# First stage of a graph kernel: 97 consecutive nodes per partition, edges packed ahead of weights, two blocks gathered ahead of the branch

**Profiler page.** One profiled execution on the slowest core, in us unless ns is written; L12 is line 12 of the kernel. 1 busy time (PEld: TensorE's weight loads), 2 busy tenths in 40 slices (PEclk: granted clock), 3 DMA queues, 4 the chain that ended last, 5 costly groups with the idle time before them and its releaser, 6 DMA issues. The chain is left out here.

```text
span 6347.7 us, 103885 instructions
## 1 busy us (share of the span) xinstructions
PE 4780.8 (75%) x19579; PEld 2479.4 (39%) x19579; DVE 2983.7 (47%) x8410; ACT 1530.0 (24%) x5109; POOL 4533.0 (71%) x4756
## 2 busy tenths in 40 slices
PE   6577777777777777887878888886777777777776
PEld 5333333333333353444444444443333333333333
DVE  6566666666666664333333333334444444444443
ACT  3222222222222241111111111111222222222222
POOL 1477777777777747777777777776777777777775
PEclk9788888888888858888888888887888888888888
DMA  8444444444444464444444444443444444444443
GB/s 215 114 131 133 132 132 131 132 133 130 131 133 133 133 191 122 123 126 124 125 125 123 125 123 125 125 124 104 131 131 131 132 129 132 130 132 130 132 131 107
DMA packets 495258, 832.58 MB, mean 131 GB/s; under 512 B 170774, under 2 KB 334947, under 8 KB 495203
## 3 DMA queue, kind: packets, MB, share of 16 engines
q0 software_dynamic: 226480, 627.90, 34.8%
q1 hardware_dynamic: 224304, 165.11, 9.4%
q10 hardware_dynamic: 44418, 38.94, 2.0%
HBM read 773.37 MB, written 58.13 MB: 131 GB/s over the span
## 5 line engine op out<-in xcount | busy, mean ns | idle before, releaser
L692 POOL DMA_INDIRECT work<-table,idx x4689 | 4454.2, 950 | 1598.3 <-issue 1275.3
L1061 PE MATMUL wide<-work,hots 128*64 128x256 f32 (+1 forms) x9378 | 2931.7, 467 | 780.5 <-DMA work<-table,idx 558.7
L1061 PEld LDWEIGHTS wide<-work,hots 128*64 128x64 f32 x9378 | 1432.3, 164 | 2007.1 <-issue 1464.5
L1687 DVE TENSOR_TENSOR sums<-sums,wide 128x128 f32 x782 | 225.5, 288 | 2044.8 <-PE wide L1077 1903.1
L795 ACT ACTIVATE group_sums<-wide 64x256 f32<-64x256 f32 (+1 forms) x1173 | 444.6, 379 | 1930.7 <-PE wide L1066 1920.2
L1066 PE MATMUL wide<-heads 64*64 64x256 f32 (+1 forms) x2346 | 877.5, 459 | 0.0
L1674 DVE TENSOR_SCALAR hots<-wide,rel_cols,heads 128x64 f32<-128x64 f32 x3126 | 811.4, 334 | 95.2 <-DVE sums L1687 91.4
L1077 PE MATMUL wide<-ident,group_sums 64*128 64x64 f32 x2346 | 383.5, 244 | 129.8 <-ACT group_sums L795 107.3
L1066 PEld LDWEIGHTS wide<-heads 64*64 64x64 f32 x2346 | 248.0, 148 | 578.8 <-issue 578.8
L1503 DVE TENSOR_TENSOR work<-work,wide 128x1024 f32<-128x1024 f32 x391 | 465.4, 1218 | 9.7 <-ACT wide L821 1.6
L1077 PEld LDWEIGHTS wide<-ident,group_sums 64*128 64x128 f32 x2346 | 231.8, 137 | 428.1 <-issue 412.7
(11 more groups left out here) (204 smaller groups left out, 2934.8 us busy)
## 6 DMA issues: line engine op xcount, KB each, us to landing
heads<-table SPq DMA_DIRECT2D x1173, 64.0 KB
work<-table,idx POOLq DMA_INDIRECT x4689
heads<-rel_flat SPq DMA_DIRECT2D x130, 192.0 KB, 3.3
table<-work SPq DMA_DIRECT2D x48, 264.0 KB, 2.3
table<-heads ACTq DMA_DIRECT2D x129, 96.0 KB
heads<-table SPq DMA_DIRECT2D x129, 96.0 KB
out<-heads ACTq DMA_DIRECT2D x129, 96.0 KB
work<-in_x SPq DMA_DIRECT2D x48, 256.0 KB, 3.0
```

The costliest lines, as they stand in the source:

```text
L692: pool.indirect_dma_start(gathered(blk.slot, widths[r])[0:blk.rows, c, 0:row_widths[r]], None, tables[r], bass.IndirectOffsetOnAxis(ap=idx ...
L1061: mm = pe.matmul(banks[2 + half][0:WINDOW, 0:widths[r]], hot[blk.slot][0:rows, c * WINDOW:(c + 1) * WINDOW], gathered(blk.slot, widths[r]) ...
L1687: dve.tensor_tensor(win, win, new, ALU.add).then_inc(R[r]["added"], 1)
```

**Starting point.**

- median of 3 runs: 6348.65 us (6345.94 to 6351.06)
- the profiled execution: time, span: 6349.58 us, 6347.7 us
- TensorE matmul busy: 4780.8 us (75%)
- GpSimd busy: 4533.0 us (71%)
- VectorE busy: 2983.7 us (47%)
- ScalarE busy: 1530.0 us (24%)
- mean DMA rate: 131 GB/s
- stretch 140 to 180 us: TensorE busy, granted clock, DMA share, rate: 30.37 of 40 us, 0.76, 0.68, 105 GB/s
- stretch 200 to 220 us: the same: 4.03 of 20 us, 0.59, 0.58, 188 GB/s

**Task.**

```python
# layer 0: attention over edges, per head
h = einsum('ni,hio->hno', x, W)
e = leaky_relu((h @ a_src)[:, src] + (h @ a_dst)[:, dst], 0.2)
e = exp(e - max(e));  s = segment_sum(e.T, dst, N)
out = segment_sum((e / (s[dst].T + 1e-10))[..., None] * h[:, src], dst, N)
x = layernorm(x + (out.reshape(N, 256) + x))
# layer 1: two weighted sums over the same edges
gcn(v, W, b) = segment_sum(w[:, None] * (v @ W)[src], dst, N) + b
f2 = gcn(x, W1, b1)
y = leaky(concat([f2, x[root]]));  y = leaky(gcn(y, W2, b2))
x = layernorm(x + leaky(concat([y, f2[root]]) @ Wl + bl))
```

**Patch.** In the first stage a batch holds the same tile columns of x, but partition p now has the nodes 97p to 97p + 96, so that a partition's rows in one transfer are consecutive in DRAM (x, `table1`, `table_dst`). The first two batches of x are loaded ahead of the edges. Destinations and sources are packed first, with one mask tile per step kept; the weights follow with the kept masks, after the scatters of the edges have begun. Four memsets of rows and one of `heads` move from VectorE and from GpSimd's start to GpSimd between the scatters, another memset of `heads` goes from VectorE to ScalarE. Rows are turned four at a time, sources first, and the first two index blocks are copied and the first two blocks gathered before the branch.

```diff
     def over_blocks(eng, step):
 
+        first_blocks(step)
+        later_blocks(eng, step)
+
+    def first_blocks(step):
+
         for slot in (0, 1):
             step(full_block(0, slot))
+
+    def later_blocks(eng, step):
+
         with eng.Fori(1, TURNS) as turn:
...
-    BASE_AT = 45
+    BASE_AT = 41
...
+    def first_nodes(table, bt):
+
+        t = bt.n0 // P
+        if t < FULL_TILES:
+            return table[0:FULL_TILES * P, :].rearrange("(p t) f -> p t f", t=FULL_TILES)[:, t:t + bt.tiles, :]
+        return nodes(table, bt)
...
-                sp.dma_start(x_in[s][0:bt.rows, 0:bt.tiles, :], nodes(x, bt)).then_inc(p0_in[s], 16)
+                sp.dma_start(x_in[s][0:bt.rows, 0:bt.tiles, :], first_nodes(x, bt)).then_inc(p0_in[s], 16)
...
-                sp.dma_start(nodes(table1, bt), row0[s][0:bt.rows, 0:bt.tiles, :]).then_inc(p0_out[s], 16)
+                sp.dma_start(first_nodes(table1, bt), row0[s][0:bt.rows, 0:bt.tiles, :]).then_inc(p0_out[s], 16)
...
-                sp.dma_start(table_dst[lo * P:whole * P, :].rearrange("(t p) a -> p t a", p=P), rec_all[:, lo:whole, :]).then_inc(parts_out, 16)
+                sp.dma_start(table_dst[0:FULL_TILES * P, :].rearrange("(p t) a -> p t a", t=FULL_TILES)[:, lo:whole, :],
+                             rec_all[:, lo:whole, :]).then_inc(parts_out, 16)
...
+            for bt in FIRST[0:2]:
+                load_x(bt)
             sp.wait_ge(rows_zero, RUNS_ZERO)
             load_runs(run_d, dst, run_in)
             load_runs(run_s, src, run_in)
-            for bt in FIRST[0:X0]:
+            for bt in FIRST[2:X0]:
                 load_x(bt)
-            load_runs(run_w, edge_weight, run_in)
+            load_runs(run_w, edge_weight, run_w_in)
...
             scatter(1, scattered, *edges)
-            scatter(0, w_scattered, *weights)
             pool.wait_ge(scattered, 16 * 4)
-            pool.wait_ge(rows_zero, ROWS_ZERO)
+            pool.wait_ge(heads_zero, 2)
             load_rows(rows_in, (flat_d, dst_rows), (flat_s, src_rows))
+            pool.wait_ge(packing, MASKS_FREE)
...
+            pool.wait_ge(packing, W_PACKED)
+            scatter(0, w_scattered, *weights)
+            for rows in (w_rows, fv_rows):
+                pool.memset(rows[P - 32:P, :], 0.0).then_inc(heads_zero, 1)
+            pool.wait_ge(heads_zero, HEADS_ZERO - 1)
+            pool.memset(heads[:, STAGED:N], 0.0).then_inc(heads_zero, 1)
...
             first_stored(p0_out, parts_out, pool)
-            by_windows(pool, gather(0), plain_gather0)
+            first_blocks(gather(0))
+            by_windows(pool, lambda: later_blocks(pool, gather(0)), plain_gather0)
...
-            act.wait_ge(packing, PLACED + 6)
+            act.wait_ge(cols_done, QUADS)
+            first_idx(0)
+            act.wait_ge(packing, CHECKED)
...
             def attend_windows():
-                first_idx(0)
                 write_iota()
+                act.wait_ge(w_saved, 48)
+                act.wait_ge(parts_out, 16 * (len(PARTS0) + 1))
+                act.activation(heads[0:HALF, 0:STAGED], zero_win[0:HALF, 0:1].broadcast_to((HALF, STAGED)), ACT.Copy).then_inc(sums_zero, 1)
...
-            dve.wait_ge(w0_ok, 1)
-            for rows, pad in ((dst_rows, 2 * N), (src_rows, 0), (w_rows, 0.0), (fv_rows, 0.0)):
-                dve.memset(rows[P - 32:P, :], pad).then_inc(rows_zero, 1)
-
-            dve.wait_ge(run_in, 16 * 12)
+            dve.wait_ge(run_in, 16 * 8)
...
             for b in range(PLACE_BITS):
                 by = 1 << b
...
-                dve.tensor_scalar(moves[:, 0:MOVED], packed[:, 0:MOVED], 1 << (SRC_BITS + b), None, ALU.bitwise_and).then_inc(packing, 1)
-                dve.wait_ge(packing, 2 * b + 7)
-                for run in (run_w, run_fv, packed):
-                    last = dve.copy_predicated(run[:, 0:MOVED - by], moves[:, by:MOVED], run[:, by:MOVED])
-                last.then_inc(packing, 1)
+                dve.tensor_scalar(masks[b][:, 0:MOVED], packed[:, 0:MOVED], 1 << (SRC_BITS + b), None, ALU.bitwise_and).then_inc(packing, 1)
+                dve.wait_ge(packing, 2 * b + 6)
+                dve.copy_predicated(packed[:, 0:MOVED - by], masks[b][:, by:MOVED], packed[:, by:MOVED]).then_inc(packing, 1)
...
+            dve.wait_ge(run_w_in, 16 * 4)
+            dve.wait_ge(packing, PLACED)
+            dve.tensor_tensor(run_fv[:, 0:MOVED], run_w[:, 1:MOVED + 1], gone[:, 1:MOVED + 1], ALU.mult).then_inc(packing, 1)
+            for b in range(PLACE_BITS):
+                by = 1 << b
+                dve.wait_ge(packing, PLACED + 1 + b)
+                for run in (run_w, run_fv):
+                    last = dve.copy_predicated(run[:, 0:MOVED - by], masks[b][:, by:MOVED], run[:, by:MOVED])
+                last.then_inc(packing, 1)
...
-            copy_cols(0, rel_cols[:, :], idx_cols[:, 0:CPAD])
-
-            dve.wait_ge(heads_zero, 1)
+            copy_cols(0, idx_cols[:, 0:CPAD])
+            copy_cols(1, rel_cols[:, :])
+
+            dve.wait_ge(heads_zero, HEADS_ZERO)
...
                 dve.wait_ge(w_saved, 48)
-                dve.wait_ge(parts_out, 16 * (len(PARTS0) + 1))
                 dve.memset(sums[:, RUNS_END:KB * N], 0.0).then_inc(sums_zero, 1)
-                dve.memset(heads[0:HALF, 0:STAGED], 0.0).then_inc(sums_zero, 1)
                 dve.wait_ge(sums_zero, 4)
```

More of the change, by code:

```diff
@@ L298, in build @@
         w_stage, fv_stage = src_f, dst_f
+        spare = RUNS_END + 4 * CPAD
+        assert spare + 2 * RW <= KB * N and RW <= 2 * CPAD
+        masks = [sums[:, spare + i * RW:spare + (i + 1) * RW].bitcast(I32) for i in (0, 1)]
         a_all, a_prod = src_f[:, 0:2 * D], dst_f[:, 0:KB * D]
@@ L317, in build @@
         STAGED = NT * (4 * H + AX // 2) + ROWT * P // 2
+        take = carve(heads[:, STAGED:N])
+        masks += [take(RW).bitcast(I32) for i in range(3)]
+        masks += [sums[:, RUNS_END + 2 * CPAD:RUNS_END + 2 * CPAD + RW].bitcast(I32), moves]
         take = carve(heads[HALF:P, STAGED:N - SELVES])
@@ L372, in build @@
         run_in, packing, scattered = sem("run_in"), sem("packing"), sem("scattered")
+        run_w_in = sem("run_w_in")
         w_scattered, w_rows_in = sem("w_scattered"), sem("w_rows_in")
@@ L441, in build @@
         assert FULL_ROWS >= P - 32 and KEPT > FULL_ROWS * CPAD
-        COLS1 = 2 * (-(-ROWT // 2))
-        COLS2 = 2 * COLS1
+        QUADS = -(-ROWT // 4)
+        COLS1, COLS2 = 2 * QUADS, 4 * QUADS
         N_CONSTS = 12
-        RUNS_ZERO, TILE_SET, ROWS_ZERO = 3, 4, 8
+        RUNS_ZERO, TILE_SET = 3, 4
+        HEADS_ZERO = 5
         SPLIT = 6
-        PACKED = 2 * PLACE_BITS + 6
+        PACKED = 2 * PLACE_BITS + 5
         PLACED = PACKED + 3
+        MASKS_FREE = PLACED + 3
+        W_PACKED = PLACED + 1 + PLACE_BITS
+        CHECKED = W_PACKED + 6
         def selves_in(r, blk):
@@ L561, in plain_ids0 @@
             def plain_ids0():
+                for s in (0, 1):
+                    sp.wait_ge(R[0]["rows"][s], 16 * BLOCK)
                 plain_ids(0)()
                 plain_ids(1)()
-            sp.wait_ge(heads_zero, 1)
+            sp.wait_ge(heads_zero, HEADS_ZERO)
             by_windows(sp, lambda: over_blocks(sp, load_block0), plain_ids0)
@@ L647, in _ @@
             pool.memset(eps4_col[:, :], EPS / 4).then_inc(mix_ok, 1)
-            pool.memset(heads[:, STAGED:N], 0.0).then_inc(heads_zero, 1)
             def scatter(half, done, *pairs):
@@ L665, in _ @@
             edges, weights = ((flat_d, run_d), (flat_s, run_s)), ((flat_w, run_w), (flat_fv, run_fv))
+            pool.wait_ge(mix_ok, 3)
+            pool.wait_ge(w0_ok, 1)
+            for rows, pad in ((dst_rows, 2 * N), (src_rows, 0)):
+                pool.memset(rows[P - 32:P, :], pad).then_inc(heads_zero, 1)
             pool.wait_ge(packing, PLACED)
@@ L681, in _ @@
             pool.wait_ge(w_scattered, 16 * 4)
+            pool.wait_ge(heads_zero, 4)
             load_rows(w_rows_in, (flat_w, w_rows), (flat_fv, fv_rows))
@@ L695, in step @@
                             ).then_inc(R[r]["rows"][blk.slot], 16)
-                return lambda: over_blocks(pool, step)
+                return step
             def plain_gather(i, r):
@@ L722, in _ @@
             stored(p1_out, pool)
-            by_windows(pool, gather(1), plain_gather(2, 1))
+            by_windows(pool, lambda: over_blocks(pool, gather(1)), plain_gather(2, 1))
             for s in (0, 1):
                 pool.wait_ge(p2_out[s], 16 * TURNS)
-            by_windows(pool, gather(2), plain_gather(3, 2))
+            by_windows(pool, lambda: over_blocks(pool, gather(2)), plain_gather(3, 2))
         @block.scalar
@@ L998, in _, with turn_cols @@
             pe.wait_ge(w0_ok, 1)
[L1000 to L1006, removed]
+            def turn_cols(nth, rows):
+                for quad in range(QUADS):
+                    at_least(pe, cols_done, nth * QUADS + quad - 3)
```

(77 more changed lines are left out.)

**Outcome.** The kernel needs nearly the same time, 0.22% less.

The changed kernel takes 6337.51 us in the median of 14 runs (6329.17 to 6343.69), the kernel before 6352.4 us in 14 runs beside it (6343.85 to 6356.69). The ratio is 0.9978, with a 95% interval from 0.9970 to 0.9986: 14.9 us faster, about half of the 28 us that were forecast. Two numbers order the traces that follow. One is the end of the loop over the node batches, where TensorE starts what comes behind it (181.63 us before). The other is the first score on VectorE (238.89 us before).

What follows compares the result with a forecast made beforehand. The first attention block's start was taken as the bound, set by TensorE's node batch loop and the 57 us to the first score. Savings of 20 + 6 + 2, some 28 us, gave 6320 us, range 6303 to 6337.

Steps and rivals of the forecast that it cites:

- term for the loop: TensorE's loop over the 50 node batches, ending at 181.6 us: shorter waits for x and an earlier start, about 20 us.
- x loaded ahead of the edges: Start of TensorE's loop over the node batches: loading x before the edges starts it 3 us earlier.
- The attention loop's code is as it was, so an earlier first block moves the end by as much: Attention blocks and later rounds keep their code, so an earlier first attention block moves the end by the same amount.
- The wait behind the store of the attention table goes: Last third of TensorE's node batch loop: the 9.63 us wait for x goes, with the store in longer pieces.
- The two other waits for x, 12.45 and 5.24 us, shrink by 8 us together: Last third of TensorE's node batch loop: these two waits for x shrink by 8 us together.
- Packing the edges ahead spreads the load rather than shortening the loop: First stage: edge scatters come some 40 us forward, which spreads the DMA load but does not shorten TensorE's loop.
- The memset of heads moved to ScalarE: Before the first score: VectorE's memset, 5.00 us and 1.18 us of idle, runs beside another on ScalarE, saving 6 us.
- Gathering ahead of the branch wins nothing, perhaps 2 us: Before the first score: early gathers win nothing there, perhaps 2 us through a freer DMA later.
- The risk that the weights, packed in a second round, fall on the stage's end: First stage's end: weight scatter and its waits cost what the stores save plus about 10 us, 6358 us; slower 0.03.

**Why only half of the predicted gain came.**

The kernel became 14.9 us faster (6352.4 to 6337.51 us, ratio 0.9978, interval 0.9970 to 0.9986); forecast were 28 us. The main cause is that TensorE's loop over the node batches waits less for x: 16.9 us in sum instead of 31.4 us, so that the loop ended 11.8 us earlier in the profiled execution. The new node order is enough for this by itself: put alone into the kernel before, it cuts the waits to 17.9 us, ends the loop 13.8 us earlier and makes the kernel faster by a ratio of 0.9981 (0.9972 to 0.9990). It is not the only way: with all of the change but the node order the waits were 23.4 us, the loop ended 4.7 us earlier, and the time came to the same ratio as with all of it, 0.9978 (0.9969 to 0.9987). The second cause is a memset of 5 us that went from VectorE to ScalarE, 5.4 us; with it put back the ratio was 0.9989 (0.9980 to 0.9998).

The forecast failed in its term for the loop, about 20 us, which measured 11.8 us: one step of it, x loaded ahead of the edges, had the wrong sign, and the relief of the waits was put too high.

- **The attention loop's code is as it was, so an earlier first block moves the end by as much: held in the main.** The first score came 17.7 us earlier, the span of that execution was 14.1 us shorter, and the median moved by 14.9 us. A single execution shows it only roughly: behind the first score the same code took between 6113.9 and 6126.8 us in four kernels run on one chip.
- **The wait behind the store of the attention table goes: held, and its cause was right.** With that store moved behind the loop in the kernel before, the wait of 9.63 us vanished and the loop ended 10.9 us earlier. The store's 80-byte pieces kept SyncE's queue busy: SyncE's issue behind it took 6.82 us before and 0.34 us with long pieces.
- **The two other waits for x, 12.45 and 5.24 us, shrink by 8 us together: optimistic.** The forecast was 17.6 us less waiting in all (9.63 and 8), measured were 14.4 us (31.4 to 16.9 us). Two kernels with the same loop code, one with the first gathers put back behind the branch and one with the memset of heads put back on VectorE, waited 20.2 and 18.0 us, that is 11.2 and 13.4 us less. The waits did not vanish but broke up into shorter ones between 68 and 123 us, where the edges and then the weights are scattered and read back.
- **x ahead of the edges starts the loop 3 us earlier: failed, with the wrong sign.** Before, the weights were ready at 17.6 us and TensorE started on x at 19.69 us, so x set the start, and the forecast put nothing for the weights, as if they stayed where they were. They did not: the two small attention vectors, from which VectorE prepares them, came into use at 19.18 us instead of 14.59 us, and x, turned from 3.78 us on, had to wait until 22.2 us. The first product began at 22.24 us instead of 21.56 us, the second batch's 2.3 us late. With x put back behind the edges in the changed kernel the vectors were used at 13.42 us, the first product came at 20.95 us and the loop ended at 166.87 us, the earliest of the kernels run. The load that went ahead held back the other load that the same product needs.
- **About 20 us in the loop: the mis-sized term.** It measured 11.8 us. Of the 8.2 us that are missing, 3.2 us are the waits, and the rest is about the start, forecast 3 us early and 2.3 us late on the second batch. The loop's end also varies: in the same two kernels it came at 171.86 and 174.78 us instead of 169.82 us, gains of 9.8 and 6.9 us.
- **Packing the edges ahead spreads the load rather than shortening the loop: held only on top of the layout.** The edge scatters started at 58.80 us instead of 94.92 us, 36 us earlier, where some 40 us were forecast. With everything changed but the node order, the waits were 23.4 us and the loop ended 4.7 us earlier than before, so the rest of the change does shorten the loop when it is without the layout. Part of this is that TensorE's 6.82 us of window bases then fell on the time in which the queue was blocked; no run separates that part. On top of the layout it adds nothing visible: the layout alone ended the loop at 167.88 us, the whole change at 169.82 us, in one execution each.
- **The memset of heads moved to ScalarE, 6 us: held.** With it put back on VectorE, the stretch from the loop's end to the first score was 56.7 us, against 51.35 us in the changed kernel and 57.26 us before.
- **Gathering ahead of the branch wins nothing, perhaps 2 us: held, at 0.9 us.** With the gathers put back behind the branch the stretch from the loop's end to the first score was 52.2 us instead of 51.35 us; in two other kernels that gather ahead it was 50.4 and 50.5 us. In the changed kernel the last of these gathers is issued 15.7 us before the first score, and GpSimd then stands still until a buffer is free.
- **The risk that the weights, packed in a second round, fall on the stage's end: did not happen.** The weight rows were asked for at 112.2 us at the latest, and the copies of the weight columns at 187.58 us had nothing to wait for.

So the direction, the store and the memset were right; the loop's gain was sized from waits taken as removable and from one load moved ahead without a look at those it would hold back. What stays open is how the rest of the waits divides between the scatters and their reloads, how much of the loop's gain the layout and the order of packing each bring where both are in, and why the vectors lose 4.6 us to two batches of x.

**What to carry to other kernels.**

Where a loop waits for loads in a queue shared with stores, count the pieces of each transfer, not its bytes: a layout that makes a partition's rows consecutive took 58% of the queue's packets away and was enough for the loop's whole gain, without a change to the arithmetic. Before a load is moved forward, list what else its first consumer needs: the start is set by the last of them, and the moved load can delay the others, as it did here. Two remedies for one wait need not add up: here the layout alone had a ratio of 0.9981, all but the layout 0.9978, and both together 0.9978. Try each alone before both are summed.

**What the runs showed of the hardware.**

- Behind a store in many short pieces SyncE's next issue is long: 6.82 and 7.72 us behind 7,168 pieces of 80 bytes, 0.34 us behind the same bytes in 128 pieces. Where the table's three stores (12,416 pieces in all) were issued back to back behind the loop, issuing them took 14.93 us.
- A wait of TensorE can cost more than its idle time. After waits of 2.33, 4.78 and 2.58 us in the changed kernel the products of a batch took 3.12, 3.83 and 3.03 us, and 2.00 us a batch later; after one of 2.82 us they took 2.00 us at once. Behind the wait of 4.78 us:

```profile
84.50 3.83 PE L1040 MATMUL wide<-work 128*128 128x272 f32 x8
88.12 0.65 PE L1031 MATMUL wide<-ident,work 128*128 128x128 f32 x4
88.61 2.00 PE L1040 MATMUL wide<-work 128*128 128x272 f32 x8
```

  The view by stretches (busy time of PE, PEld, DVE, ACT, POOL, then the granted clock, DMA share and GB/s) has the clock at 0.50 there, the lower level of 1.2 GHz, and at 1.00 just behind it:

```profile
83.60:88.00 4.40, 4.40 (x12) 3.49 (x13) 4.37 (x3) 0.60 (x1) 3.19 (x6) 0.50 0.89 232
88.20:92.00 3.80, 3.80 (x22) 3.27 (x21) 2.83 (x2) 2.38 (x6) 0.69 (x1) 1.00 0.98 226
```

- One code's first stage is not equal from execution to execution: the waits for x were 16.9, 20.2 and 18.0 us in three kernels with the same loop code, and the loop ended at 169.82, 171.86 and 174.78 us, so that a gain of 3 us in it can't be read from one trace.
